# Two RWKV layers on one core: hardware loops written out as straight code, and the group norm's centring applied to weights and state

## The diff under test

All hardware loops are replaced by straight code for the eight iterations, with constants in the waits. What an iteration does for its neighbours is written only where that neighbour exists, so the feed-forward half of zeros, the three memsets that prepared it, the unused first half at the end and the reload of attention weights there are gone. The batches of the first layer are read from `x`; the copies of three batches from `x` to `out` at the start are gone. Two weight loads (`WO`, `vectors_f`) move ahead of the first iteration. Mean subtraction per head is done once on the columns of the value weights (once a layer, DVE) and on the initial state (once), so that the recurrence's output has zero mean per head; `raw` goes, and the two centring products become one product that adds the bonus to the accumulated sum. Cut to its core:

```diff
-            with dve.Fori(0, LAYERS) as layer:
...
-                with dve.Fori(0, B) as b:
-                    it = layer * B + b
...
+            for n in range(N):
+                after = n > 0
+                ahead = n + 1 < N
...
-            def raw(it, c):
-                act.wait_ge(reduced.sem, reduced.at(it, GROUPS * (c + 1)))
-                if c > 0:
-                    act.wait_ge(var_ready.sem, var_ready.at(it, c))
-                nc.scalar.activation(sq[:], py[c % 2][:], ACT.Identity).then_inc(raw_ready.sem, 1)
...
-                                           start=q == 0, stop=q == GROUPS - 1)
+                                           start=q == 0, stop=False)
...
-            def centre(it, c):
-                pe.wait_ge(raw_ready.sem, raw_ready.at(it, c + 1))
-                pe.wait_ge(uv_ready.sem, uv_ready.at(it, c + 1))
-                nc.tensor.matmul(py[c % 2][:], cst[:, CENTRE], uv[:], start=True, stop=False)
-                nc.tensor.matmul(py[c % 2][:], cst[:, CENTRE], sq[:], start=False, stop=True).then_inc(centred.sem, 1)
+            def add_bonus(n, c):
+                pe.wait_ge(uv_ready.sem, uv_ready.at(n, c + 1))
+                nc.tensor.matmul(py[c % 2][:], cst[:, IDENT], uv[:], start=False, stop=True).then_inc(y_ready.sem, 1)
...
+            def centre_values(layer):
+                dve.wait_ge(weights_a_in.sem, weights_a_in.at(layer, 4 * 16))
+                for i in range(CT):
+                    heads = wa[:, WV, i].rearrange("p (c a h b) -> p c h a b", c=CT, a=VG, b=GROUPS)
+                    nc.vector.tensor_reduce(vmean[:, i], heads, mybir.AxisListType.XY, ALU.add).then_inc(vsum_done.sem, 1)
+                dve.wait_ge(vsum_done.sem, vsum_done.at(layer, CT))
+                nc.vector.tensor_scalar(vmean[:], vmean[:], 1.0 / S, None, ALU.mult).then_inc(vmean_done.sem, 1)
+                dve.wait_ge(vmean_done.sem, vmean_done.at(layer, 1))
+                for i in range(CT):
+                    for c in range(CT):
+                        heads = wa[:, WV, i, P * c:P * (c + 1)].rearrange("p (a h b) -> p a h b", a=VG, b=GROUPS)
+                        mean = vmean[:, i, c].unsqueeze(1).unsqueeze(3).broadcast_to([P, VG, P // S, GROUPS])
+                        ins = nc.vector.tensor_tensor(heads, heads, mean, ALU.subtract)
+                    ins.then_inc(wv_ready.sem, 1)
...
+            centre_state()
+            nc.vector.memset(hid2[DD + DM:], 0.0).then_inc(zeros_ready.sem, 1)
             statistics(0)
-            nc.vector.memset(xr2[:], 0.0).then_inc(xr2_ready.sem, 1)
-            nc.vector.memset(kk[:], 0.0).then_inc(kk_ready.sem, 1)
-            nc.vector.memset(gate[:], 0.0).then_inc(xk2_ready.sem, 1)
             shift_attention(0)
+            centre_values(0)
             mix(0, 0, 3 * CT)
...
+                if ahead:
+                    mix(n + 1, CT + 3, 2 * CT)
+                if n == B - 1:
+                    centre_values(1)
...
-                act.wait_ge(home.sem, home.at(it, 16 * B))
-                act.dma_start(xres[:], out_t[bass.ds(b, 1)][0]).then_inc(xres_in.sem, 16)
+                if after:
+                    act.wait_ge(home.sem, home.at(n - 1, 16))
+                act.dma_start(xres[:], source(n)).then_inc(xres_in.sem, 16)
```

More of the change, by code:

```diff
@@ L147, in build @@
         side = [py[0], pbonus]
-        full = [flag(f"work_full{b}", PER_BANK[b], primed=1) for b in range(WORK)]
+        full = [flag(f"work_full{b}") for b in range(WORK)]
         side_full = [flag(f"side_full{b}", len(SIDE) // 2) for b in range(2)]
         consts_in = flag("consts_in")
-        gates_passed = flag("gates_passed")
         power_ready = flag("power_ready")
@@ L229, in build @@
[L229 to L232, removed]
+        READ = {"w": (exp_done, CT), "v": (v_ready, CT), "k": (k_ready, CT), "r": (r_ready, CT), "g": (gate_ready, CT),
+                "xc": (xc_ready, CT), "fk": (relu_done, CT), "wo": (xatt_ready, TT), "fr": (rr_ready, TT), "fv": (gated_done, TT)}
+        SIDE_READ = {("xa", c): (xa_ready, c + 1) for c in range(CT)}
         for i, job in enumerate(MIXES):
-            LEFT[job] = mterm_done, i + 1
@@ L235, in build, with source @@
-        LEFT["maa_hidden",] = hid_ready, 1
-        LEFT["hidden2",] = hid2_ready, 1
+            SIDE_READ[job] = mterm_done, i + 1
+        SIDE_READ["maa_hidden",] = hid_ready, 1
+        SIDE_READ["hidden2",] = hid2_ready, 1
         out_t = out.rearrange("b (i p) c -> b p i c", p=P)
         x_t = x.rearrange("b (i p) c -> b p i c", p=P)
-        def bank(it, job):
-            return work[START[job] if it is None else BANK[job]]
+        def source(n):
+            return (x_t if n < B else out_t)[n % B]
@@ L245, in side_bank, with bank, take @@
+        def bank(job):
+            return work[INDEX[job] % WORK]
         def side_bank(job):
             return side[SIDE_BANK[job]]
[L248 to L259, removed]
+        def take(engine, job):
+            engine.wait_ge(full[INDEX[job] % WORK].sem, INDEX[job] // WORK + 1)
@@ L291, in _ @@
             load_attention(0)
+            load_f(0, WO)
             load_f(0, FK)
-            with sp.Fori(0, LAYERS) as layer:
-                with sp.Fori(0, B) as b:
-                    it = layer * B + b
[L296 to L305, removed]
-                        if j == 1:
[L307 to L312, removed]
+            sp.dma_start(vf[:], vectors_f[0]).then_inc(vectors_f_in.sem, 16)
@@ new lines, in _ @@
+            for n in range(N):
+                if n > 0:
+                    sp.wait_ge(xatt_ready.sem, xatt_ready.at(n - 1, TT))
+                    load_f(n - 1, FR)
+                for j in range(NGROUP):
+                    c, q = j // GROUPS, j % GROUPS
+                    if q == 0:
+                        sp.wait_ge(v_ready.sem, v_ready.at(n, c + 1))
+                    if n > 0:
+                        if j == 1:
+                            sp.wait_ge(xc_ready.sem, xc_ready.at(n - 1, CT))
+                        if j == SLOTS and n % B == 0:
+                            sp.wait_ge(xr2_ready.sem, xr2_ready.at(n - 1, CT))
+                            sp.dma_start(vf[:], vectors_f[n // B]).then_inc(vectors_f_in.sem, 16)
@@ L321, in _ @@
[L321 to L337, removed]
+                            take(sp, ("fr", n - 1, TT - 1))
+                            load_f(n, WO)
@@ new lines, in _ @@
+                    if j >= SLOTS:
+                        sp.wait_ge(reduced.sem, reduced.at(n, j - SLOTS + 1))
+                    for i in range(VG):
+                        sp.dma_start(ring[:, j % SLOTS, i], spread(c, VG * q + i)).then_inc(vb_in[j % SLOTS].sem, 16)
+                if n > 0:
+                    take(sp, ("fv", n - 1, TT - 1))
+                    load_f(n, FK)
+                if n == B - 1:
+                    sp.wait_ge(gate_ready.sem, gate_ready.at(n, CT))
+                    load_attention(1)
@@ L371, in normalise, with receptance @@
                                          bias=offset[:, half, t:t + 1]).then_inc(normed_ready[half].sem, 1)
-            def receptance(it):
+            def receptance(n):
                 for t in range(TT):
-                    nc.scalar.activation(rr[:, t], (work[BANK["fr", t]] if it is not None else last[t])[:],
-                                         ACT.Sigmoid).then_inc(rr_ready.sem, 1)
-            def ffn_key(it, c):
-                if it is None:
-                    it = LAYERS * B
-                    act.wait_ge(last_fk.sem, c - 1)
-                    nc.scalar.activation(kk[:, c], work[c - 2][:], ACT.Relu).then_inc(relu_done.sem, 1)
-                else:
-                    leave(it, ("fk", c), kk[:, c], ACT.Relu, relu_done)
-                act.wait_ge(relu_done.sem, relu_done.at(it, FK_ORDER.index(c) + 1))
+                    if n < N - 1:
+                        if t == 0:
+                            take(act, ("fr", n, TT - 1))
+                            for s in range(TT - 1):
+                                take(act, ("fr", n, s))
+                        nc.scalar.activation(rr[:, t], bank(("fr", n, t))[:], ACT.Sigmoid).then_inc(rr_ready.sem, 1)
+                    else:
+                        act.wait_ge(last_fr.sem, TT)
+                        nc.scalar.activation(rr[:, t], last[t][:], ACT.Sigmoid).then_inc(rr_ready.sem, 1)
@@ L526, in _ @@
-            ffn_key(None, 2)
-            ffn_key(None, 3)
-            act.wait_ge(last_fr.sem, TT)
-            receptance(None)
+            leave_w(0, 0)
+            leave_tile(0, "v", 0, vt, v_ready)
+            leave_tile(0, "k", 0, kt, k_ready)
+            leave_tile(0, "r", 0, rt, r_ready)
+            for n in range(N):
+                after = n > 0
+                ahead = n + 1 < N
+                leave_w(n, 1)
+                leave_tile(n, "v", 1, vt, v_ready)
+                leave_tile(n, "k", 1, kt, k_ready)
+                if after:
```

(294 more changed lines are left out.)

688 lines of the change are left out of this document (237 added, 451 removed).

## The computation

```python
xn = layer_norm(x, ln1_w, ln1_b)
sx = token_shift(xn, state[i1])                       # previous token minus this one
xxx = tanh((xn + sx * maa_x) @ maa_w1)                # 5 branches of 32
x5 = xn + sx * (maa_stack + xxx @ maa_w2)             # inputs of w, k, v, r, g
w = exp(-exp(time_decay + tanh(x5[w] @ decay_w1) @ decay_w2))
r, k, v = x5[r] @ Wr.T, x5[k] @ Wk.T, x5[v] @ Wv.T
g = silu(x5[g] @ Wg.T)
def step(s, (r_t, k_t, v_t, w_t)):                    # scan over tokens, s is 16 x 16 for each head
    a = k_t[:, None] * v_t[None, :]
    return a + w_t[:, None] * s, r_t @ (u * a + s)
att = scan(step, s0)
m = mean(att over each head's 16 channels)            # group norm
att = (att - m) * rsqrt(mean((att - m) ** 2) + EPS) * gn_w + gn_b
x = x + (att * g) @ Wo.T
xn2 = layer_norm(x, ln2_w, ln2_b); sx2 = token_shift(xn2, state[i0])
rr = sigmoid((xn2 + sx2 * fmaa_r) @ fWr.T)
kk = square(relu((xn2 + sx2 * fmaa_k) @ fWk.T))
x = x + rr * (kk @ fWv.T)
```

## The kernel as it stood

| what | value |
|---|---|
| time, median of 3 runs | 1903.81 us (1902.74 to 1905.13) |
| span of the profiled execution | 1900.4 us, 3.4 us under the median of the timed runs |
| DVE busy | 1734.9 us, 91% of the span |
| PE busy, ACT busy | 1592.4 us (84%), 544.0 us (29%) |
| DVE busy in 60 to 120 us, the first groups of the first iteration | 59.61 of 60 us |
| DVE busy in 0 to 60 us, before the first group | 35.70 of 60 us |
| DVE busy in 292 to 520 us, about one iteration | 216.23 of 228 us |
| DVE busy in 1840 to 1900 us, the end | 22.38 of 60 us |
| instruction queues | 0.45 MB moved in 49 packets |

### Profiler output for the unedited kernel

How to read it: one execution, slowest core, us unless ns; L and a number is a source line. 1 busy time by engine, 2 the same in 40 slices (tenths; PEclk the granted TensorE clock), 3 DMA queues, 4 the chain that set the end, 5 groups by cost and what they waited for, 6 DMA issues and landing times.

```text
span 1900.4 us, 16154 instructions
## 1 busy us (share of the span) xinstructions
PE 1592.4 (84%) x4418; PEld 627.8 (33%) x4418; DVE 1734.9 (91%) x1966; ACT 544.0 (29%) x755; POOL 218.4 (11%) x168
## 2 busy tenths in 40 slices
PE   5898797887888888986989879788888888888699
PEld 2233342333333333332333334223333333333233
DVE  5999989999899988999889997999889999899982
ACT  2032231423223321332313223142223333132231
POOL 0011101110011100110001110111001110012000
PEclk9899898998999998998989989899899889898799
DMA  7355223551345413456135523455135641455611
GB/s 296 107 141 144 74 82 104 145 145 55 89 128 146 124 44 97 124 156 207 66 106 137 145 66 95 109 142 140 44 91 131 152 113 44 108 136 146 206 44 45
DMA packets 94593, 222.16 MB, mean 117 GB/s; under 512 B 7328, under 2 KB 7840, under 8 KB 88096
## 3 DMA queue, kind: packets, MB, share of 16 engines
q1 hardware_dynamic: 80144, 190.25, 36.3%
q10 hardware_dynamic: 14400, 31.46, 5.2%
HBM read 78.03 MB, written 12.58 MB: 48 GB/s over the span
## 4 chain that ended last, share of the span: by engine, by line
DVE 46%; issue 30%; PE 20%; DMA 2%; DVEq 1%; ACT 1%; SPq 0%; POOL 0%; ACTq 0%; POOLq 0%
DVE states L658 17%; DVE ring L667 10%; DVE ring L650 7%; PE work L810 5%; PE pbonus L885 4%; PE py L885 3%; PE py L895 2%; PE work L819 1%; DVE stats L694 1%; DVE stats L761 1%; DVE xr L685 1%; DVE rt L606 1%; PE py L918 1%; DVE xres L758 1%; DMA mw<-in_maa_w 1%
## 5 line engine op out<-in xcount | busy, mean ns | idle before, releaser
L658 DVE TENSOR_TENSOR_SCAN states<-wt,srow,ring 128x512 f32<-128x512 f32 x512 | 614.5, 1260 | 0.0
L650 DVE TENSOR_TENSOR ring<-ring,kt 128x1024 f32<-128x1024 f32 x256 | 300.7, 1214 | 30.9 <-issue 30.9
L558 POOL COPY states<-srow 128x4 f32<-128x4 f32 x128 | 190.3, 1487 | 1197.7 <-DVE ring L667 1195.0
L918 PE MATMUL py<-ring,cst 128*32 128x512 f32 x1024 | 166.7, 728 | 182.8 <-DVE ring L667 182.6
L667 DVE TENSOR_TENSOR ring<-states,rt 128x1024 f32<-128x1024 f32 x256 | 298.9, 1207 | 0.0
L810 PE MATMUL work<-xa,wa 128*128 128x512 f32 x264 | 145.1, 699 | 3.1 <-DVE xa L612 3.1
L810 PE MATMUL work<-mix_v,wa 128*128 128x512 f32 x264 | 123.6, 612 | 0.2 <-DVE mix_v L612 0.2
L810 PE MATMUL work<-mix_k,wa 128*128 128x512 f32 x264 | 122.3, 606 | 0.2 <-DVE mix_k L612 0.2
L819 PE MATMUL work<-wf,ya 128*128 128x512 f32 x256 | 119.8, 617 | 0.0
L819 PE MATMUL work<-wf,kk 128*128 128x512 f32 x256 | 117.6, 603 | 0.0
L918 PEld LDWEIGHTS py<-ring,cst 128*32 128x32 f32 x1024 | 21.4, 115 | 290.4 <-DVE ring L667 266.9
(11 more groups left out here) (112 smaller groups left out, 1906.6 us busy)
## 6 DMA issues: line engine op xcount, KB each, us to landing
ring<-vt SPq DMA_DIRECT2D x512, 256.0 KB
wf<-in_weights_f SPq DMA_DIRECT2D x35, 1024.0 KB, 9.8
wa<-in_weights_a SPq DMA_DIRECT2D x12, 1024.0 KB, 12.7
mix_k<-out ACTq DMA_DIRECT2D x8, 1024.0 KB, 11.5
out<-xres ACTq DMA_DIRECT2D x8, 1024.0 KB, 4.3
xres<-out ACTq DMA_DIRECT2D x8, 1024.0 KB, 5.2
mw<-in_maa_w SPq DMA_DIRECT2D x3, 1280.0 KB, 7.6
mix_k<-in_x ACTq DMA_DIRECT2D x1, 1024.0 KB, 6.5
```

Source lines behind the costliest of these rows:

```text
L558: nc.gpsimd.tensor_copy(states[:, :, 0], srow[:, c, VG * q:VG * q + VG]).then_inc(column_ready.sem, 1)
L650: nc.vector.tensor_tensor(part, part, kt[:, h:h + 1].broadcast_to([P, 2, T]), ALU.mult).then_inc(kv_done.sem, 1)
L658: nc.vector.tensor_tensor_scan(states[:, i, 1:], wt[:, h], ring[:, s, i], srow[:, c, VG * q + i:VG * q + i + 1], ALU.mult, ALU.add).then_i ...
L918: ins = nc.tensor.matmul(py[c % 2][Q * i:Q * (i + 1), :], cst[:, REDUCE, Q * q:Q * (q + 1)], ring[:, j % SLOTS, i], start=q == 0, stop=q = ...
```

## Expected

DVE was taken to bound the kernel, with PE bounding the end. The terms 36 + 5 + 38 + 5 - 14 gave 70 us less, 1834 us, with a range of 1802 to 1862 us.

## Measured

| | before | after |
|---|---|---|
| time, median of 4 runs | 1903.28 us (1902.41 to 1905.13) | 1833.2 us (1830.1 to 1835.0) |
| span of the profiled execution | 1900.4 us | 1828.3 us (timed at 1830.1 us) |
| DVE busy | 1734.9 us, 91% | 1701.9 us, 93% |
| PE busy | 1592.4 us, 84% | 1497.4 us, 82% |

The account below looks back on a forecast made before the run.

Parts of the forecast that it names:

- Loop turns: At loop boundaries: DVE's unexplained idle, six times before a group's first product and once before the bonus weights, goes; minus 36 us.
- way to a slower kernel: Throughout: straight code must be fetched, DVE stops 5 us every 80 instructions, 24 stops, 120 us, about 1954 us; slower: 0.04.
- The feed-forward half of zeros: First pass of the loop body: eight DVE instructions of 682 ns go; minus 5 us.
- The end: After the last groups, PE-bound: without unused work the tail's key product starts near 1824 instead of 1862.18; minus 38 us.
- the last groups end near 1790: End of the last iteration: without the unneeded load and unused mixing and projections, the last groups finish near 1790 us.
- The load that nobody needs: Near the end: DVE was said to wait for an unneeded load from 1782.75 to 1790.33 us.
- The serial chain behind the last group: Behind the last groups: group norm, output product, layer norm and transposes, one behind the other, take some 25 us.
- two further key tiles: At the end: two key tiles that the old loop interleaved take 6.87 us more.
- Centring the weights and the state on DVE: Four reductions and sixteen subtractions, 8 us a layer, partly hidden at the start; with the state's centring plus 14 us.
- Shorter waits through the short norm chain: Waits for mixing products: dropping `raw` and a centring product takes nothing off DVE but may shrink them; minus 5 us.
- the centring's move: Group norm's mean: centring work on DVE, plus 14 us, taken with shorter mixing waits, minus 5 us; net cost 9 us.

## Review

### Why the prediction came out: right in direction and time, with terms mis-sized in opposite directions

The forecast was 1834 us as a sum of five terms; 1833.2 us were measured, 70.1 us less than before. The main cause is that the turns of the hardware loops are gone (a turn is the step from the end of a loop's body back to its start): with the loop over batches alone written out, and everything else of the old kernel kept, the time fell from 1903.1 to 1867.7 us, by 35.4 us, half of the whole. Next comes the unused first half that the old loop body ran at the end for a ninth batch that does not exist (norm, mixing, first projections and their loads): put back into the new kernel alone, it costs 25.5 us.

- **Loop turns, forecast 36 us: right, at 35 to 40 us.** The old trace has DVE idle for 5.0 to 5.3 us at each turn, with nothing to wait for, while it is nearly full otherwise (busy for 216.23 of 228 us in an iteration, the gap included). Six of seven turns gone gave 35.4 us (95% interval 31.6 to 38.4 us; the six gaps in the trace add up to 30.9 us); the seventh kept its 5.0 us in that run and is gone in the new kernel. The forecast took these gaps as the loop's own and not as the price of waits against registers, and the run, which kept those waits, bears that out. The forecast's way to a slower kernel, straight code fed so slowly that DVE stops for 5 us every 80 instructions, did not come true: no group in the new trace waits for "issue", though the instruction queues moved 0.82 MB instead of 0.45 MB. No run shows where the 80 would come from.
- **The feed-forward half of zeros that the loop body ran in its first pass, forecast 5 us: right.** The first iteration's groups take 164.53 us instead of 170.02.
- **The end, forecast 38 us: too large, 25.5 us.** The step that failed first is "the last groups end near 1790" (a group is DVE's product with the keys, four scans and the product with the receptances, over 9 us together). DVE in the old trace, ends of its last two groups and the work between them:

```profile
1787.20 2.33 DVE L667 TENSOR_TENSOR ring<-states,rt 128x1024 f32<-128x1024 f32 x2
...
1794.45 1.29 DVE L592 TENSOR_TENSOR sx<-xa 128x512 f32<-128x512 f32 x2 [4.33 <-ACT xa L416]
...
1806.51 2.33 DVE L667 TENSOR_TENSOR ring<-states,rt 128x1024 f32<-128x1024 f32 x2
```

The end near 1790 us is that of the last group but one. The load that nobody needs was taken for a wait of DVE from 1782.75 to 1790.33 us, but DVE worked on that group meanwhile and stood idle for 4.33 us only, after it. The last group's end at 1808.84 us, less the 12.75 us that the new trace saves within the last iteration's groups, is 1796 us: 6 us of the miss. The serial chain behind the last group was put at 25 us and takes 31.05: 6 us more. The two further key tiles were put at 6.87 us; all four take 16.20 us, where the old trace has twice 6.87, at a granted clock of 0.85 in that stretch, after PE was busy for only 14.27 of 31 us in the chain ahead of them (clock 0.70 there): 2.5 us more. (The forecast's own parts add up to 1822 us and not 1824, which takes 2 us off the miss.) The unused work had also covered a wait in that chain: DVE's 8.4 us for the last group norm is in the new trace and not in that of the kernel with the unused half put back.

- **Centring the weights and the state on DVE, in place of the group norm's mean on PE, forecast plus 14 us: 10.6 us.** Without this work, on the same short norm chain, the kernel takes 1822.61 us. Set against each other, the intervals of the two kernels allow 4 to 16 us, so the forecast is not clearly off; the two traces show 8.4 us. The instruction times of the forecast were good (677 ns for a reduction, 286 ns for a subtraction), but sixteen subtractions in a row take 3.32 us rather than 16 times 0.28, and at the start more than half of the work fell into a wait of DVE for the first hidden product: the first group came only 2.95 us later.
- **Shorter waits through the short norm chain (one product of PE in place of a copy out of PSUM and two products), forecast 5 us: too low, 12.8 us.** This is the difference between the old chain in straight code (1835.44 us) and the short chain without the centring work (1822.61 us); their intervals allow 7 to 20 us. The traces show 0.85 us of it behind an iteration's groups wherever the clock stayed full there, and 2.8 us at the end (81.36 against 78.60 us). The rest is not pinned down, as the low clock falls on different iterations in each execution, at 1.7 to 3 us a time.

Net, the centring's move was forecast to cost 9 us and gives 2.2 us, which is not clear of noise (1835.44 against 1833.2 us, the ratios' intervals overlap); the end was forecast 12.5 us too good. These two errors nearly cancel, so the sum's nearness to the measured time is partly luck. The parts add up to 35.4 + 5.0 + 5.5 + 25.5 + 2.2 = 73.6 us against 70.1 measured; the 3.5 us left over are within the scatter of the runs. The copies from `x` to `out` that went and the two weight loads that moved were not run apart; without the centring work the straight code starts its first group at 67.03 us, the old kernel at 66.50, so the start shows no gain from them.

### What to carry to other kernels

Where an engine is full within a loop and idle at its turns with nothing to wait for, write the loop out: the price can be read off as the gap in front of the body's first instruction, times the turns (here six gaps of 30.9 us together, where writing the loop out gave 35.4 us). Work that runs only because a loop body is uniform costs what it holds up on the path to the end, less the waits that it had been filling, so lay out the serial chain that remains, instruction by instruction, before pricing its removal. A rewrite that moves work off one engine's chain onto the full engine can come out even: measure the two halves apart before keeping it.

### What the runs showed of the hardware that was not expected

A turn of the loop costs DVE 5.0 to 5.3 us of idle time, and its sequencer more. At the turn near 728 us of the old kernel the branch record ends at 728.57 us, DVE runs dry at 730.84 us, and the next record of the sequencer starts at 735.66 us (start, length):

```profile
728.50 0.06 DVEq L718
...
729.52 1.33 DVE xr L598 x2
730.84 4.82 issue
735.66 0.14 DVEq L718
```

In all seven turns 7.0 to 7.2 us lie between the branch and that next record; what DVE still had queued hid some 2 us of them. The branch takes 0.06 us and the register instructions around it 0.04 to 0.14 us each, so neither is the price. PE, ACT, POOL and SP go on within 0.3 us of their own branches. Within the gap from 730.9 to 736 us the instruction queue moved one packet (DMA queues of that window: packets, MB, share):

```profile
q1 hardware_dynamic: 423, 0.69, 53.3%
q14 instruction: 1, 0.01, 0.6%
```

Each of the seven turns has one such packet of 8 KB, which starts 4.9 to 5.0 us after DVE's branch. That suggests that DVE waits for instructions; no run shows whose instructions the packet holds, so the cause of the stop stays open. The Trainium skill, page "Advanced Engine Details and Errata", section "Control Flow Timing", gives a compare-and-branch about 108 ns. The idle time of a turn as measured here is some fifty times that, and the measured gap is what a loop must be priced with.

A low clock can do good, as far as the order of events tells. Between the groups of two iterations the new kernel takes 45.01 us where PE keeps its full clock and some 48 us where it falls. Ahead of a 45.01 us stretch PE had run longer at 1.2 GHz some 20 us earlier (granted clock 0.54, against 0.79 ahead of a slow stretch, in the 11 us compared). It had been late with work that nobody waited for, and was idle 2.22 instead of 4.04 us ahead of the work that DVE does wait for. No run sets the clock to test this.
